# Moving two batches of cross attention's row maxima into the end of the layer before it, and reordering the ends of three layers

**Profile.** How to read it: one execution, slowest core, us unless ns; L and a number is a source line. 1 busy time by engine, 2 the same in 40 slices (tenths; PEclk the granted TensorE clock), 3 DMA queues, 4 the chain that set the end, 5 groups by cost and what they waited for, 6 DMA issues and landing times. The chain is left out here.

```text
span 1823.2 us, 38485 instructions
## 1 busy us (share of the span) xinstructions
PE 1534.3 (84%) x14926; PEld 1047.5 (57%) x14926; DVE 1180.4 (65%) x2122; ACT 1069.0 (59%) x1626; POOL 512.8 (28%) x589
## 2 busy tenths in 40 slices
PE   5999988989996799930997999999989999945775
PEld 4777656656664344310785666666656777633554
DVE  7866745667772345889454666777466776516985
ACT  4888740656663236988321666655445665626995
POOL 2254452024435000000121011121211232246995
PEclk9999996899997899975898999999879999976888
DMA  3223336566632001363003454444444555221001
GB/s 122 85 91 101 104 121 149 123 143 156 138 93 84 1 0 70 127 239 118 0 1 79 88 94 82 86 84 89 89 108 115 143 139 132 79 68 44 30 29 36
DMA packets 243778, 167.64 MB, mean 92 GB/s; under 512 B 114832, under 2 KB 236048, under 8 KB 243600
## 3 DMA queue, kind: packets, MB, share of 16 engines
q1 hardware_dynamic: 243600, 165.18, 35.4%
HBM read 91.20 MB, written 73.92 MB: 91 GB/s over the span
## 5 line engine op out<-in xcount | busy, mean ns | idle before, releaser
L604 ACT ACTIVATE self_probs<-self_bank 128x512 f32<-128x512 f32 x512 | 268.6, 601 | 105.0 <-PE self_bank L506 104.0
L737 DVE TENSOR_REDUCE self_neg_max<-self_bank 128x2 f32<-128x512 f32 x256 | 158.8, 682 | 99.5 <-PE self_bank L514 99.3
L737 DVE TENSOR_REDUCE shared_neg_max<-self_bank 128x2 f32<-128x512 f32 x256 | 160.1, 680 | 89.6 <-PE self_bank L514 89.6
L737 DVE TENSOR_REDUCE cross_neg_max<-cross_bank 128x2 f32<-128x512 f32 x256 | 160.0, 681 | 55.2 <-PE cross_bank L514 54.4
L604 ACT ACTIVATE cross_probs<-cross_bank 128x512 f32<-128x512 f32 x256 | 134.1, 600 | 55.6 <-PE cross_bank L506 55.3
L514 PE MATMUL cross_bank<-cross_rows 16*128 16x256 f32 x1024 | 144.1, 445 | 4.7 <-DMA cross_rows<-turned 4.7
L506 PE MATMUL cross_bank<-cross_rows 17*128 17x256 f32 x1024 | 135.0, 409 | 12.9 <-ACT cross_probs L604 6.6
L506 PE MATMUL self_bank<-shared_rows,shared_k_rows 17*128 17x256 f32 x1024 | 134.5, 412 | 7.5 <-issue 4.0
L514 PE MATMUL self_bank<-shared_k_rows,shared_rows 16*128 16x256 f32 x1024 | 138.6, 421 | 0.7 <-DVE shared_neg_max L737 0.3
L514 PE MATMUL self_bank<-self_rows 16*128 16x256 f32 x1024 | 133.3, 404 | 4.7 <-DMA self_rows<-self_rows_turned 4.6
L506 PE MATMUL self_bank<-self_rows 17*128 17x256 f32 x1024 | 131.5, 396 | 4.5 <-DMA self_rows<-self_rows_turned 1.7
(11 more groups left out here) (251 smaller groups left out, 3573.3 us busy)
## 6 DMA issues: line engine op xcount, KB each, us to landing
ffn_x_turned<-ffn_up SPq DMA_DIRECT2D x24, 512.0 KB, 4.5
phase_heads<-phase_heads_t SPq DMA_DIRECT2D x16, 512.0 KB, 2.9
cross_rows<-turned SPq DMA_DIRECT2D x64, 128.0 KB, 4.5
cross_heads<-cross_heads_t SPq DMA_DIRECT2D x16, 512.0 KB, 4.8
self_rows_turned<-self_qk_t SPq DMA_DIRECT2D x16, 512.0 KB, 3.1
self_rows<-self_rows_turned SPq DMA_DIRECT2D x64, 128.0 KB, 4.4
shared_heads<-self_heads_t SPq DMA_DIRECT2D x16, 512.0 KB, 3.0
turned<-cross_xc_t SPq DMA_DIRECT2D x12, 512.0 KB
```

What stands on the lines that cost most here:

```text
L604: nc.scalar.activation(probs[:, half, h % 8, :], bank("scores", n * H + h)[:, :], ACT.Exp, scale=exp_scale).then_inc(exp_done, 1)
L737: nc.vector.tensor_reduce(neg_max[:, u % 2, plain_head(i), :], bank("plain", u * H + i)[:, :].rearrange("p (t s) -> p t s", t=NT), AXX, AL ...
```

**Old kernel.**

| What | us |
|---|---|
| median of 3 runs | 1830.37 |
| the profiled execution | 1825.02 |
| its span | 1823.2 |
| phase attention's last exponential ends (L1143) | 251.46 |
| phase attention's last norm on GpSimd ends (L1216) | 284.68 |
| cross's first two batches of maxima (L737) | 294.66 to 314.09 |
| first maxima of cross's step 0, beside its first exponentials | 315.62 |
| granted TensorE clock, share of full, 295 to 325 us | 0.50 |
| DMA share from 290 to 295 and from 295 to 300 us | 1.11 and 1.16 |
| cross's end: save of the heads of batch 15 / save of the reciprocals of batch 14 / read of the sums of batch 15 | 569.86 / 570.32 / 575.58 |
| shared's end: end of the last norm (L694) | 1639.81 |

**Computes.**

```python
x = _layernorm(x + _L0_attn_ref(...))    # phase attention: scores from sines and cosines, causal
x = _layernorm(x + _L0_xattn_ref(x, ctx))# "cross": q = x, k = v = ctx, 16 heads of 16 columns
x = _layernorm(x + _L0_ffn_ref(...))     # fake-quantised feed-forward
x = _layernorm(x + _L1_attn_ref(...))    # "self"
x = _layernorm(x + _L1_xattn_ref(...))   # "shared": one key/value head
x = _layernorm(x + _L1_ffn_ref(...))     # ternary feed-forward

# _L0_xattn_ref
scores = jnp.einsum('bthd,bshd->bhts', q, k)     # q and k scaled by d ** -0.25
w = jax.nn.softmax(scores, axis=-1)
out = jnp.einsum('bhts,bshd->bthd', w, v).reshape(B, T, W)
return out @ w_proj.T + b_proj
```

**Patch.** The plain scores and maxima of cross's batches 0 and 1 are formed inside phase attention, behind its last exponential. For that, the turning of the first two batches of x and context moves into steps 14 and 15, their rows are read into the tile of the sines, and 32 groups of two matmuls and a reduce follow, in five PSUM banks. The ternary weights' work moves two steps earlier. Cross then starts with a read of rows and finished maxima, and steps -2 and -1 have no plain scores. In the last step but two of phase, cross and shared, the reciprocals of batch 14 are saved and its dense reads issued ahead of the save of the heads of batch 15. The norm of batch 15 in each of these layers is done by VectorE in place of GpSimd.

```diff
+MAX_BEFORE = {"cross": 2, "self": 0, "shared": 0}
+def has_plain(kind, u):
+    return in_range(u) and u >= MAX_BEFORE[kind]
...
         if cross:
             read_rows(0)
+            read_max(0)
+            read_rows(2)
+            load_c(0)
         load_weights()
         for n in range(FIRST_STEP, LAST_STEP + 1):
             yield
-            if in_range(n + 1):
+            if has_plain(kind, n + 1):
                 save_max(n + 1)
             if cross:
-                if n + 3 > 0 and in_range(n + 3):
+                if n + 3 not in (0, 2) and in_range(n + 3):
                     read_rows(n + 3)
...
+            if project and n == B:
+                save_recips(n - 2)
+                read_dense(n - 2)
             if project and in_range(n - 1):
                 save_heads(n - 1)
...
-            if project and in_range(n - 2):
+            if project and n != B and in_range(n - 2):
                 save_recips(n - 2)
...
@@ GpSimd's norm
+            if project and u == B - 1:
+                return
...
@@ VectorE of cross and shared
+        def norm_last():
+            u = B - 1
+            dve.wait_ge(rstd_ready, 2 * u + 2)
+            dve.wait_ge(normed, NT * u)
+            for t in range(NT):
+                nc.vector.tensor_scalar(x_rows(u)[:, t, :], z[:, u % 2, t, :], mean_var[:, u % 2, t, 0:1], rstd[:, t:t + 1],
+                                        ALU.subtract, ALU.mult).then_inc(normed, 1)
...
+                if project and i == 11 and n - 3 == B - 1:
+                    norm_last()
...
@@ phase_attention, SyncE
+            def read_next(u):
+                sp.wait_ge(next_saved[u], 16)
+                sp.wait_ge(scores_ready, PAIRS * (B - 1 + u))
+                for j in range(4):
+                    sp.dma_start(waves[32 * j:32 * j + DH, u, :, :, :].rearrange("p c q s -> p (c q) s"),
+                                 turned_dram[u].rearrange("(q j d) s -> j d q s", j=4, d=DH)[j]).then_inc(next_rows[u], 16)
+            def save_maxima(u):
+                sp.wait_ge(max_turned, u + 1)
+                sp.dma_start(max_dram[u].rearrange("h (t a j) -> a (h t) j", t=NT, a=4), max_blocks[:, u, :]).then_inc(max_saved, 16)
...
+                if n == B:
+                    save_recips(n - 2)
+                    read_dense(n - 2)
+                    read_next(0)
                 if in_range(n - 1):
                     save_heads(n - 1)
...
+                if n == B:
+                    save_next(1)
                 if in_range(n - 1):
                     read_sums(n - 1)
...
+                if n == B:
+                    read_next(1)
+                if n == B + 1:
+                    save_maxima(0)
+                    save_next(2)
+                    save_next(3)
+            save_maxima(1)
...
@@ phase_attention, TensorE
+                    if n == B - 1:
+                        pe.wait_ge(next_moved, 2)
...
+            def plain(u, h):
+                i = u * H + h
+                if h == 0:
+                    pe.wait_ge(next_rows[u], 64)
+                if i >= len(plain_banks):
+                    pe.wait_ge(max_taken, i - len(plain_banks) + 1)
...
+                quad, r = h // 4, 32 * (h % 4)
+                for c in range(NT):
+                    mm = nc.tensor.matmul(banks[:, plain_banks[i % len(plain_banks)], c * S:c * S + S], waves[r:r + DH, u, 0, quad, c * P:c * P + P],
+                                          waves[r:r + DH, u, 1, quad, :], start=True, stop=True)
+                mm.then_inc(plain_ready, 1)
...
+                if n in (B - 2, B - 1):
+                    turn_next(2 * (n - B + 2))
+                    turn_next(2 * (n - B + 2) + 1)
                 if n == B:
-                    for job in range(2 * EARLY):
+                    for job in range(4, 2 * EARLY):
                         turn_next(job)
+                if n in (B, B + 1):
+                    for h in range(H):
+                        plain(n - B, h)
...
@@ phase_attention, VectorE
             for n in range(FIRST, LAST + 1):
                 if in_range(n - 2):
                     invert(n - 2)
+                if n == B + 1:
+                    for h in range(H // 2, H):
+                        take_max(0, h)
+                    turn_max(0)
...
-                if n in (16, 17):
-                    ternary(n - 16)
+                if n in (14, 15):
+                    ternary(n - 14)
...
                 if in_range(n - 3):
                     residual(n - 3)
+                if n == B:
+                    for h in range(H // 2):
+                        take_max(0, h)
+                if n == B + 1:
+                    for h in range(H):
+                        take_max(1, h)
+                    turn_max(1)
+                if n - 3 == B - 1:
+                    norm_last()
```

More of the change, by code:

```diff
@@ L171, in wait_taken, with attentions @@
         elif name == "plain":
-            pe.wait_ge(self.max_taken, number + 1)
+            pe.wait_ge(self.max_taken, number + 1 - MAX_BEFORE[self.kind] * H)
         else:
             pe.wait_ge(self.moved[name], number + 1 - (TURNED_BEFORE[self.kind] if name in ("xT", "cT") else 0))
-def attentions(nc, held, sems, order, x_all, consts, inputs, turned_dram, x_peaks=None):
+def attentions(nc, held, sems, order, x_all, consts, inputs, turned_dram, max_drams, x_peaks=None):
     ring = bank_order(order)
@@ L185, in attentions @@
         for kind, (ctx_dram, weights) in inputs.items():
-            last = attention(nc, kind, stack, held, sems, ring, stages, banks, tiles, x_all, consts, ctx_dram, weights, turned_dram, x_peaks, last)
+            last = attention(nc, kind, stack, held, sems, ring, stages, banks, tiles, x_all, consts, ctx_dram, weights, turned_dram, max_drams[kind], x_peaks, last)
             stages[kind] = last
@@ L218, in _, with attention @@
                 next(programs[kind], None)
-def attention(nc, kind, stack, held, sems, ring, stages, banks, tiles, x_all, consts, ctx_dram, weights, turned_dram, x_peaks, earlier):
+def attention(nc, kind, stack, held, sems, ring, stages, banks, tiles, x_all, consts, ctx_dram, weights, turned_dram, max_dram, x_peaks, earlier):
     ident = consts["ident"]
@@ L229, in attention @@
     project = not own
-    E = TURNED_BEFORE[kind]
+    E, M = TURNED_BEFORE[kind], MAX_BEFORE[kind]
     CS = 6 if cross else 2
@@ L389, in save_max @@
         def save_max(u):
-            sp.wait_ge(max_turned, u + 1)
-            wait(sp, max_saved, 16 * u)
+            sp.wait_ge(max_turned, u + 1 - M)
+            wait(sp, max_saved, 16 * (u - M))
             sp.dma_start(max_dram[u].rearrange("h (t a j) -> a (h t) j", t=NT, a=4), max_blocks[:, u % 2, :]).then_inc(max_saved, 16)
         def read_max(u):
-            sp.wait_ge(max_saved, 16 * (u + 1))
+            wait(sp, max_saved, 16 * (u + 1 - M))
             wait(sp, max_in, 16 * u)
@@ L442, in sync @@
             yield
-            if in_range(n + 1):
+            if has_plain(kind, n + 1):
                 save_max(n + 1)
             if cross:
-                if n + 3 > 0 and in_range(n + 3):
+                if n + 3 not in (0, 2) and in_range(n + 3):
                     read_rows(n + 3)
-                if in_range(n + 6):
+                if n + 6 > 0 and in_range(n + 6):
                     load_c(n + 6)
@@ L451, in sync @@
                 save_rows(n + 3)
-            if in_range(n + 1):
+            if in_range(n + 1) and not (cross and n + 1 == 0):
                 read_max(n + 1)
+            if project and n == B:
+                save_recips(n - 2)
+                read_dense(n - 2)
             if project and in_range(n - 1):
@@ L486, in pair @@
             u = n + AHEAD
-            now, ahead = in_range(n), in_range(u)
+            now, ahead = in_range(n), has_plain(kind, u)
             if now:
@@ L683, in gpsimd @@
         else:
-            for slot in range(4):
+            for slot in (0, 2, 1, 3):
                 pool.memset(k_rows[:, slot, :, :], 1.0).then_inc(rows_set, 1)
@@ L808, in vector @@
             for i in range(H):
-                if in_range(n + AHEAD):
+                if has_plain(kind, n + AHEAD):
                     take_max(n + AHEAD, i)
@@ L824, in vector @@
                     statistics(n - 3)
-                if cross and i == 13 and in_range(n - 4):
+                if cross and i == 13 and in_range(n - 4) and n - 3 < B - 1:
                     see_x(n - 4)
-            if in_range(n + AHEAD):
+                if cross and i == 13 and n - 3 == B - 1:
+                    see_x(n - 3)
+                if cross and i == 5 and n - 3 == B - 1:
+                    see_x(n - 4)
+            if has_plain(kind, n + AHEAD):
                 turn_max(n + AHEAD)
@@ L903, in phase_attention @@
         xc_t = phase[:, :, :, :, :].rearrange("p u i q s -> p (u i q s)").rearrange("p (u c s) -> p u c s", c=2 * DT, s=S)
-        free = ("d0", "d1", "v", "xT", "V0", "V1", None)
```

(63 more changed lines are left out.)

36 lines of the change are left out of this document (19 added, 17 removed).

**Effect.** The edit cost 0.93% of the run time.

The kernel became slower: 1845.89 us, median of 5 runs (1841.94 to 1849.59), against 1830.38 us for the kernel before (5 runs, 1826.36 to 1831.61). The ratio is 1.0093, with a 95% interval of 1.0072 to 1.0114. The profiled execution took 1849.06 us, with a span of 1847.2 us.

A forecast was written before the change was run, and what follows sets the result against it. Three places were taken to matter: phase's drain to cross's step 0 (about +1 us), shared's end (-4.5) and cross's end (-3). The sum, -6.5, less about 1 for longer steps, gave -5.5 and 1825 us, range 1814 to 1834.

The forecast's parts named there:

- phase's end: Phase attention's drain: takes 19.3 us of reduces, two residuals and a stall or two, ending 8 to 14 us later than 284.7.
- 19.3 us of reduces: Cross's two batches of maxima, 9.65 and 9.61 us of gapless VectorE, taken out of cross's start and put into phase's drain.
- a rest for residuals and stalls: In phase attention's drain: two residuals and a stall or two, added to the 19.3 us of reduces.
- The rows of batch 0: In phase's drain: rows read back from DRAM, which the first reduce waits for, there at about 267 us.
- cross's step 0: Cross's start: step 0 begins 17 to 19 us behind the first read, against 29, a gain of 10 to 12 us.
- the fifth context tile: Cross's start: issued 7.0 us behind the first read into a saturated DMA, must land before the turning ahead of step 0.
- the ends: Ends of shared and cross: gain about 4.5 us in shared and about 3 in cross.
- The last norm on VectorE: Shared's end: the last norm takes some 0.6 us on VectorE, against 2.43 on GpSimd in phase's like case.
- batch 15's sums 2.7 us sooner: Shared's end: with batch 14's reciprocals and dense reads ahead, batch 15's sums are read about 2.7 us earlier.
- The strongest way to the other side: Phase's drain: 16-row matmuls at half clock outpaced by VectorE, end 20 us later, time about 1836 us; chance of slower 0.14.

**Why the prediction was wrong.**

The forecast was 1825 us, a little faster, from 1814 to 1834. The kernel took 1845.89 us against 1830.38.

**The main cause.** Moving the maxima of cross's first two batches into phase attention's end, with the reads of rows that they need, made that end 17.9 us longer, from 33.2 to 51.1 us between the last exponential and the last norm, while cross's start, which the maxima left, became only 4.4 us shorter, from 29.5 to 25.1 us between the first read and the first exponential. With the maxima moved and every layer's end left as it was, the kernel took 1.0100 times the time before (1.0061 to 1.0139); with only the layers' ends changed it took 1.0004 times (0.9979 to 1.0029).

**Step that failed: phase's end, forecast to come 8 to 14 us later, came 21.9 us later.** The forecast added 19.3 us of reduces and a rest for residuals and stalls to the time at which the rows of cross's batch 0 would be back. This chain did set the end, but two of its terms were too small.
- The rows of batch 0 were taken to be there at about 267 us; the first plain scores began at 274.18 after a wait of 10.12 us for them, 7.2 us late. With the rows read sooner in the queue, the first reduce began at 262.36 instead of 276.28 and the last norm ended 9.7 us sooner.
- The forecast end of 292.7 to 298.7 us left 6.4 to 12.4 us for residuals and stalls; from the first plain scores to the last norm some 13 us passed beside the 19.3 us of reduces. The sum had two residuals, but not that they alternate with TensorE: reduces, then an output projection of 3.8 us, a residual, reduces, a projection, a residual. From the first reduce to the last residual's start 26.8 us passed for 19.3 us of reduces.

Without this chain a second one would have held the end nearly as long, and the forecast left it out: batch 15's own way through DRAM among the added transfers. After the change its heads were ready for their projection at 291.27 us, 15.5 us later than before (275.73); the projection began at 299.39, 8.1 us later still, behind the plain scores of cross's batch 1. Without the plain scores and reduces, but with the reads of the rows, phase's end from the last exponential to the last norm was 43.8 us instead of 51.1; with the rows read sooner and the reduces kept, 44.2; with the maxima left in cross, 33.2 to 34.0. So the transfers hold the end without the reduces. That the reduces would hold it without the transfers isn't shown, since they need the rows. Without the reduces, batch 15's heads took 10.05 us to land behind the rows. Moving the reads of the rows behind the read of batch 15's sums, again without the reduces, didn't help (44.3 us): the reciprocals' save then stood 7.7 us in the issuing queue behind a read that waited for another save. The Trainium skill, "DMA: Bandwidth & Descriptors", section "Anatomy of one DMA — SWDGE (gpsimd) path", says that DMA engines don't wait on semaphores and that such a wait happens on the issuing sequencer before dispatch; by that, one waiting issue holds all that stand behind it, and the trace of that last run agrees, with issues from SyncE (the save was ready at 272.58 and issued at 280.26). A further 4.1 us come from later last exponentials (251.46 to 255.52). Part of that is the turning of x and context, which now also stands in step 15: after the change the scores begin 3.66 us behind the start of the last projection of values, before 2.04. The rest wasn't taken apart, and this time varied from 252.7 to 257.7 in the runs that turn early.

**Step that failed: cross's step 0, forecast to begin 17 to 19 us behind cross's first read, began 25.1 us behind it.** The mechanism was right: with the maxima gone, the fifth context tile behind the other transfers sets the start. TensorE waited 19.60 us for it. Only the size was off: the DMA share was 1.12 from 310 to 330 us, and the tile, issued 10.9 us behind the first read, was there 11.0 us later, 3.2 us ahead of the first exponential. With that tile issued first, the start took 15.4 us, counted from its read. Before the change the same transfers ran beneath the reduces, so those 19.3 us of a gapless VectorE were not what the start would lose without them.

**Step that failed: the ends, forecast to gain about 7.5 us, gained 2.5.** The last norm on VectorE did what was said: 0.74 us for 2.43 on GpSimd. Putting batch 14's reciprocals and dense reads ahead of batch 15's heads was forecast to bring batch 15's sums 2.7 us sooner. They were read 7.3 us behind the last copy of heads in shared and 7.1 in cross, where it had been 5.8 in both. The forecast holds only if the heads still land some 3 us behind their issue, as they did before (3.0 us, the median in shared). Behind batch 14's four reads they needed 5.7 and 5.9 us, and their issue came 1.6 and 1.2 us behind the copy, where it had been 0.1. Changed alone, the ends made no difference that could be measured.

Against the middles of these three forecasts, the misses are 10.9, 7.1 and 5.0 us; the measured time lies 20.9 us above the 1825 forecast.

**The strongest way to the other side** that was named, that matmuls of 16 rows at half clock would set a slower pace than VectorE, isn't what happened. The clock was low (0.57 from 274 to 300 us), but the reduces of 0.60 us each ran without gaps inside a batch (16 in 9.62 us, as before: 9.65). The size named for it, phase's end 20 us later, was about right by luck: the 21.9 us have the causes above.

**What stays open.** In the profiled pair, cross's steps after the start take 9.5 us longer, at a mean granted clock of 0.90 for 0.94 before. They took 253.3 us at 0.93 with the maxima moved alone, as little as before (254.3), and 258.1 at 0.91 with the ends changed alone. So this isn't shown to belong to the change, and why the clock fell more often in some executions stays open. The other terms, 18.2 us at step 0 less 2.5 us at the ends, make 15.7 us, beside 15.5 between the medians; they are read from one execution of each kernel, so the closeness may be chance.

**What to carry to other kernels.**

A stretch in which one engine runs without gaps may hide a second limit of nearly the same length. Before work is moved out of it, add up what the other queues do there (here 20 us of DMA at a share of 1.12) and forecast the shortened stretch by that. Work put into the end of a pipeline because its engines stand idle must also get its data there in time, and it stands in each engine's order ahead of the last batch's own chain: here the last projection began 8.1 us after its heads were ready. In a chain through DRAM, reads moved from behind a save to ahead of it make the save go out later and land later: here the wait that they left was filled by the landing.

**What the runs showed of the hardware.**

- TensorE's granted clock stood at 0.50, its lower level of 1.2 GHz, from 331 to 345 us in cross's step 0, while TensorE was busy for 14.00 of 14.00 us; and at 0.57 from 274 to 300, busy for 25.32 of 26. Before either stretch it had been nearly idle (0.88 of 20 us and 1.81 of 12).
- The time from a 512 KB save to its landing depends on what stands ahead of it: the heads of a batch took 2.9 us in phase and 3.0 in shared before the change (medians of 16 each). Batch 15's in shared needed 5.72 us directly behind batch 14's four reads (1639.86 to 1645.58, after the change), and batch 15's in phase 10.05 us behind such reads and one batch's rows (268.06 to 278.11, without the reduces).
